# Halving a chunk's sums by an accumulating DMA from GpSimd instead of an addition on VectorE

### Which function is being tuned?

```python
e = stack([tbl_f[ids[:, f]] for f in range(32)], axis=1)       # (1024, 32, 32)
def _cin_forward(x0, filters):                                 # two layers of 128
    prev, outs = x0, []
    for W in filters:
        z = einsum('bhd,bmd->bhmd', x0, prev)
        cur = relu(einsum('bpd,pn->bnd', z.reshape(b, h * m, d), W[0]))
        prev = cur
        outs.append(cur)
    return sum(concatenate(outs, axis=1), axis=-1)
h = concatenate([_cin_forward(e, (filter_0, filter_1)), dense_ctx], axis=1)
h = maximum(h @ W_top1 + b_top1, 0)
h = maximum(h @ W_top2 + b_top2, 0)
y = h @ W_top3
```

### What does the change do?

`halve` moves from VectorE's list (behind bank 15, in the last chunk 11) into GpSimd's, between the next chunk's first and second addition. It waits there for the last two additions of the chunk before, and issues a DMA that reads two parts of `acc_pool` (512 KB) and adds them to the other two in place. `finish` part 0 waits for that DMA's landing.

```diff
-DVE_HALVE, DVE_C0, DVE_Z0, DVE_Z1 = 15, 24, 29, 22
+DVE_C0, DVE_Z0, DVE_Z1 = 24, 29, 22
-POOL_FINISH, LAST_POOL_FINISH = (1, 1), (4, 5)
+POOL_HALVE, POOL_FINISH, LAST_POOL_FINISH = 0, (1, 1), (4, 5)
...
 @block.gpsimd
+            def halve(c):
+                for at in range(ADDS_BEFORE[c + 1] - 2, ADDS_BEFORE[c + 1]):
+                    wait_added(at)
+                s = acc_pool[:, c % 2]
+                nc.gpsimd.dma_start(s[:, :, 0:2], s[:, :, 2:4], accum_op=ALU.add).then_inc(halved, 16)
             def finish(c, part):
...
                     pool.wait_ge(mac_done, MACS[c, BANKS1 - 1])
-                    pool.wait_ge(halved, c + 1)
+                    pool.wait_ge(halved, 16 * (c + 1))
...
                 for j in range(len(ADDS[c])):
                     add(c, j)
                     if c > 0:
+                        if j == POOL_HALVE:
+                            halve(c - 1)
                         for part in range(2):
                             if j == (POOL_FINISH if c < LAST else LAST_POOL_FINISH)[part]:
                                 finish(c - 1, part)
...
 @block.vector
-            def halve(c):
-                for at in range(ADDS_BEFORE[c + 1] - 2, ADDS_BEFORE[c + 1]):
-                    dve.wait_ge(dma_added[at % SUMS] if at in BY_DMA else pool_added, ADDED[at])
-                s = acc_pool[:, c % 2]
-                nc.vector.tensor_tensor(s[:, :, 0:2], s[:, :, 0:2], s[:, :, 2:4],
-                                        ALU.add).then_inc(halved, 1)
...
-                    if i == (DVE_HALVE if c < LAST else LAST_HALVE) and c > 0:
-                        halve(c - 1)
```

More of the change, by code:

```diff
@@ L81 @@
 POOL_GATHER = (0, 1, 2, 3)
-POOL_FINISH, LAST_POOL_FINISH = (1, 1), (4, 5)
+POOL_HALVE, POOL_FINISH, LAST_POOL_FINISH = 0, (1, 1), (4, 5)
 POOL_LO = [(0, 2), (0, 2)] + [()] * LAST
-LAST_HALVE, LAST_Z1, LAST_Z1_LOW, LAST_Z1_ADD, LAST_ZT, LAST_TURN, LAST_KEEP = 11, 20, 22, 26, 27, 30, 31
+LAST_Z1, LAST_Z1_LOW, LAST_Z1_ADD, LAST_ZT, LAST_TURN, LAST_KEEP = 20, 22, 26, 27, 30, 31
 LAST_FINISH = (18, 24, 29)
```

### What does the profiler show before the change?

How to read it: one execution, slowest core, us unless ns; L and a number is a source line. 1 busy time by engine, 2 the same in 40 slices (tenths; PEclk the granted TensorE clock), 3 DMA queues, 4 the chain that set the end, 5 groups by cost and what they waited for, 6 DMA issues and landing times. The chain is left out here.

```text
span 244.6 us, 3833 instructions; the slowest of 8 cores (241.5 to 244.6 us)
## 1 busy us (share of the span) xinstructions
PE 232.6 (95%) x1017; PEld 182.4 (75%) x1017; DVE 218.1 (89%) x595; ACT 201.7 (82%) x679; POOL 155.1 (63%) x119
## 2 busy tenths in 40 slices
PE   7589978999999899999999999999999999999986
PEld 6366756888877667787878877788778787888775
DVE  1578999979998999989998999999998999789981
ACT  4277879899989787999889997999798979987911
POOL 4744685751794857883797369863818164988940
PEclk9999999999999999999999999999999999999999
DMA  4446957866967198647956694938790546940000
GB/s 74 99 120 189 255 130 138 198 188 160 233 150 159 38 207 204 155 99 151 258 120 131 118 264 106 192 80 227 152 196 15 106 65 121 273 94 0 0 3 0
DMA packets 19559, 33.45 MB, mean 137 GB/s; under 512 B 2385, under 2 KB 9042, under 8 KB 19538
## 3 DMA queue, kind: packets, MB, share of 16 engines
q0 software_dynamic: 7856, 15.21, 35.4%
q1 hardware_dynamic: 11538, 17.41, 23.4%
q10 hardware_dynamic: 144, 0.59, 0.8%
HBM read 17.61 MB, written 0.92 MB: 76 GB/s over the span
## 5 line engine op out<-in xcount | busy, mean ns | idle before, releaser
L681 DVE SCALAR_TENSOR_TENSOR acc_dve<-ring,ecol,acc_dve 128x128 f32<-128x128 f32 x392 | 107.7, 345 | 5.3 <-PE ring L889 2.9
L887 PE MATMUL ring<-f1l,c0h 128*128 128x512 f32 x256 | 102.7, 401 | 4.0 <-DVE f1l L767 2.2
L888 PE MATMUL ring<-f1h,c0h 128*128 128x512 f32 x256 | 100.8, 394 | 0.0
L889 PE MATMUL ring<-f1h,c0l 128*128 128x512 f32 x256 | 100.8, 394 | 0.0
L515 ACT ACTIVATE scaled_t<-ring,ecol 128x128 f32<-128x128 f32 x318 | 90.9, 412 | 7.6 <-PE ring L889 7.2
L887 PEld LDWEIGHTS ring<-f1l,c0h 128*128 128x128 f32 x256 | 48.1, 188 | 19.7 <-DVE acc_dve L681 4.1
L889 PEld LDWEIGHTS ring<-f1h,c0l 128*128 128x128 f32 x256 | 48.1, 188 | 11.2
L888 PEld LDWEIGHTS ring<-f1h,c0h 128*128 128x128 f32 x256 | 48.2, 188 | 10.3
L382 POOL DMA_DIRECT2D acc_pool<-scaled_t x30 | 31.3, 1052 | 28.3 <-ACT scaled_t L515 28.3
L350 POOL DMA_INDIRECT emb<-in_table,table_row x32 | 35.1, 1096 | 9.0 <-issue 8.7
L515 ACT ACTIVATE acc_pool<-ring,ecol 128x128 f32<-128x128 f32 x112 | 36.0, 391 | 0.1
(11 more groups left out here) (121 smaller groups left out, 230.9 us busy)
## 6 DMA issues: line engine op xcount, KB each, us to landing
acc_pool<-scaled_t POOLq DMA_DIRECT2D x18, 512.0 KB, 5.3
eshift<-scratch SPq DMA_DIRECT2D x28, 256.0 KB, 5.7
e<-scratch SPq DMA_DIRECT2D x21, 256.0 KB
acc_pool<-scaled_t POOLq DMA_DIRECT2D x12, 256.0 KB, 6.9
w_raw<-in_w SPq DMA_DIRECT2D x8, 256.0 KB, 8.0
acc_pool<-w_raw POOLq DMA_DIRECT2D x3, 512.0 KB
scratch<-emb SPq DMA_DIRECT2D x14, 64.0 KB
w_raw<-in_wt SPq DMA_DIRECT2D x1, 768.0 KB, 5.2
```

Of the source, the lines that this page charges most:

```text
L681: nc.vector.scalar_tensor_tensor(out=acc, in0=t, scalar=e, in1=acc, op0=ALU.mult, op1=ALU.add).then_inc(mac_done, 1)
L887: pe.matmul(o, ch, f1l[:, h:h + HPB], start=True, stop=False)
L888: pe.matmul(o, ch, f1h[:, h:h + HPB], start=False, stop=False)
L889: pe.matmul(o, cl, f1h[:, h:h + HPB], start=False, stop=True).then_inc(filled, 1)
```

### How fast was the old version?

| | |
|---|---|
| device time, median of 3 (range) | 248.03 us (247.94 to 248.79) |
| span of the profiled execution, slowest core (all cores) | 244.6 us (241.5 to 244.6) |
| busy: TensorE, VectorE, ScalarE, GpSimd | 232.6, 218.1, 201.7, 155.1 us |
| the halving, VectorE L694 | 7 times, median 1.224 us, last start 219.2 us |
| accumulating DMA, issue on GpSimd L382 | 35 times, median 0.99 us |
| the same, issue to landing | 3.6, 5.9, 8.1 us (min, median, max) |
| GpSimd L391 waits for the halving | 7 times, 10.8 us |
| from 62 to 222 us: TensorE busy, VectorE busy | 158.4, 153.5 of 160 us |
| from 62 to 222 us: TensorE and its weight load wait for VectorE | 4.1, 2.2, 1.1, 0.5 and 0.4 us, 8.3 in sum |
| from 62 to 222 us: ScalarE `z1h` waits for GpSimd `c1` | 6 times, 2.1 us |

### What did the forecast say?

TensorE was taken to set the pace in the middle chunks (158.4 of 160 us busy). 248.0, less 1 for VectorE's relief, plus 1 for later `c1`, plus 3 at the end: near 251; predicted 250.8 us, 8 in 10 between 247.8 and 254.5.

### What happened to the run time?

Slower: a run takes 18.4% more time than it did.

The changed kernel takes 294.69 us (median of 4 runs, 292.18 to 296.02) against 248.11 us: a ratio of 1.184, 95% interval 1.179 to 1.189, 46.6 us slower. The span of the profiled execution is 292.7 us (288.9 to 292.7 over the cores), the mean granted TensorE clock 0.924 and 0.927 on the two dies against 1.000 before.

A forecast was written before the change was run, and what follows sets the result against it.

The forecast's parts named there:

- 5.3 us for the landing: In a middle chunk, the halving DMA is issued at about 90.4 us and lands 5.3 us later, at 95.7 or later.
- or later: In a middle chunk, the halving may land after 95.7 us, since it stands behind the first addition's DMA; no size given.
- The middle chunks: VectorE's relief against later halved sums: a gain and a loss that nearly cancel, 0 to 1 us lost in sum.
- the ring of six PSUM banks: In the middle chunks, the six banks hide from TensorE most of `c1` coming 2 to 3 us later.
- The relief of VectorE: 7 halvings of 1.22 us leave VectorE, 8.6 us in all; at best 1 to 3 us comes back.
- The last chunk's standstill: GpSimd stands still about 3 us for the previous chunk's last DMA before issuing the halving; not made good before joining.
- the last chunk's term: At the end, `c1` ends near 229 us instead of 225.8, adding about 3 us to the kernel.
- The direction: Whole kernel: slower by over 0.5%, chance 0.74; within 0.5%, 0.14; faster by over 0.5%, 0.12.

### Why was the prediction wrong?

The main cause of the measured outcome: the halving DMA lands 13.9 us after its issue, because in five of the seven chunks it shares the DMA engines with the loads that SyncE issues just before it, and TensorE has about 1 us of slack for what depends on it. GpSimd's joining addition, which needs the halved sums, waits 10 us in each such chunk, and TensorE stands still for 36.3 us in all, waiting for the rounded layer output `z1l`. With the loads held back until the halving was done, the DMA landed in 5.1 us and 20.0 of the 46.6 us came back; with two of the loads spread from 4 DMA engines over 16 (and so issued over 4.8 us instead of 1.1), it landed in 10.6 us and 20.2 us came back. With the halving back on VectorE and a DMA of the same size issued into a spare tile, for which nobody waits, 28 us came back and 19 stayed.

The prediction took 5.3 us for the landing, the median over all 512 KB additions by DMA of the kernel before, and added "or later". This is the step that failed. That median comes mostly from other stretches than the one in which the halving runs. What is under way there was known from the kernel before: SyncE's queue issues its loads up to 89.9 us, and the DMA engines are 0.97 busy from 88 to 92 us. The page showed the effect as well: of the additions that GpSimd issues in this stretch, with 256 KB each, the landing took 6.9 us at the median, longer than the 5.3 us of those with twice the bytes.

```profile
85.20 3.53 SPq L324 DMA_DIRECT2D eshift<-scratch  x4
88.78 1.12 SPq L329 DMA_DIRECT2D e<-scratch  x2
88.00:92.00 4.00, 3.63 (x17) 2.64 (x16) 4.00 (x12) 4.00 (x15) 3.51 (x3) 1.00 0.97 245
acc_pool<-scaled_t POOLq DMA_DIRECT2D x12, 256.0 KB, 6.9
```

In the changed kernel the landing there is 13.0 to 14.7 us. Where no loads ran, in the sixth chunk, it was 5.6 us, near the forecast, and the lag behind the kernel before shrank by 0.4 us. The other steps:

- The landing was forecast without the shape of the loads beside it. In the chunk around 110 us the DMA engines are only 0.2 to 0.3 busy from about 9.5 us after its issue on, yet the halving isn't done: a quarter of the engines still has both the loads and the halving to move. The Trainium skill's page "DMA: Bandwidth & Descriptors", section "Rules for kernel authors", says that an outermost dimension smaller than 16, such as a leading broadcast, confines a DMA to at most that many engines; for these two loads it is a broadcast of 4. The run with these loads cut into four agrees: the stretch at 0.2 to 0.3 is gone. The halving moves pieces of 1 KB, the other 512 KB additions pieces of 4 KB; what the small pieces add beside the loads was not tested.
- The middle chunks were taken as a loss and a gain that nearly cancel, since the ring of six PSUM banks would hide a `c1` (the chunk's output sums before rounding) that comes 2 to 3 us later. It came 8.3 us later than before, counted from the chunk's first addition. The ring covered 4 us (in the chunk around 110 us ScalarE stopped at 106.2 and TensorE at 110.1, which then stood still for 6.2 us), and TensorE itself also has the result in its list, behind bank 28: before, `z1l` was done at 100.7 us and TensorE took it at 101.7. Each of the five chunks with loads added 6 to 10 us to the lag, 42.4 us in all.
- TensorE's clock was no term of the sum. In the chunk around 110 us the granted clock was 1.00 until TensorE stood still, and averaged 0.76 over the 5 us from 110 to 115 us and 0.69 over the next 7 us; over the kernel it was 0.924. TensorE's busy time for the same 1017 matmuls grew by 11.6 us, from 232.6 to 244.2 us; that is the size of the clock's part as an estimate, and no run shows it by itself.
- The relief of VectorE, 8.6 us, was real and worth nothing: VectorE was busy for 16.2 us less and stood waiting 49.4 us for `z1h`.
- The last chunk's standstill, forecast at 3 us, was right in mechanism and nearly in size: 2.8 us when GpSimd's wait alone was put into the kernel before, 4.5 us in the changed kernel.

The direction was right by the last chunk's term alone, which is 3 to 4.5 us of the whole. For the middle chunks, where nearly all of the time was lost, the forecast had a balance of nothing, and the late landing only as a remark.

Left open: why a DMA for which nobody waits still costs 19 us over the kernel before. In that run VectorE was busy 17.5 us longer, mostly in products that stood against GpSimd's additions; that this is what slowed the kernel was read from the trace and not tested alone. Holding the loads back costs some 9 us in the kernel before as well, and of the other 18 us that the changed kernel still loses with it only the last chunk's 2.8 are accounted for. Loads held back and loads spread were not tried together.

### What carries over to other kernels?

Before work moves from an engine to a DMA that something waits for, read the landing time and how busy the DMA engines are in the very stretch where it will run, not the median of the page, and look what the other queues issue just ahead of it. Then count the slack of the consumer's consumer: here the engine that sets the pace had 1 us. Look also for a load whose outermost dimension is small: cutting two of them into four pieces each, with not a byte less moved, gave back 20.2 us here (they were also issued over a longer time).

### What did the runs show of the hardware?

- The same accumulating DMA (512 KB, SBUF to SBUF, pieces of 1 KB) landed 5.1 us after its issue with no loads beside it, 10.6 us with two of the loads beside it cut up so that they use 16 engines, and 13.9 us with the same two on 4 engines (medians on the slowest core).
- GpSimd took 1.3 to 1.8 us to issue it, against 0.99 us for the other additions by DMA at the median.
- VectorE's 128x512 product of two SBUF tiles took 0.67 us alone; two that met two 2.4 us additions of GpSimd took 4.68 us together.
- TensorE's matmuls of 128x512 started 0.23 us apart at a granted clock of 1.00 and 0.43 us apart at 0.50, the level that the clock had from 113 to 119 us, after TensorE had stood still from 110.1 us.
